# Tables loaded into the place of their low parts, five of the first unit's picks in float32, the tenth feature picked in every unit

## The edit

The tables are no longer loaded into four borrowed places. All ten are loaded as float32 into `raw`, which takes the same memory as `lo`; the low part is subtracted in place, over the raw table. In the first unit the ten picks go in the order 0, 5, 1, 6, 2, 7, 3, 8, 4, 9. Those of 0 to 4 use high and low parts as before. Those of 5 to 9 are products of the raw table with the one-hot matrix in float32, one product for a chunk instead of two, and the low parts of these five tables are made only while the second unit is picked. The tenth feature is picked in the first unit too, so that its two gathers fall away. TensorE begins with 30 products of zeros, and the wait for the identity matrix moves behind the first unit's picks. The zeros and the dense values of the first two units are loaded right after the weights.

```diff
-LAST_IN = range(1, UNITS)
+LAST_IN = range(UNITS)
...
+UNSPLIT = range(NP // 2, NP)
+FIRST_ORDER = [k for pair in zip(range(NP // 2), UNSPLIT) for k in pair if k < NP - 1 or 0 in LAST_IN]
+TABLE_ORDER = FIRST_ORDER + [k for k in range(NP) if k not in FIRST_ORDER]
+HIGH_ORDER = sorted(TABLE_ORDER, key=lambda k: TABLE_ORDER.index(k) + (3 if k in UNSPLIT else 0))
+PICKS = [(0, k) for k in FIRST_ORDER] + [(u, k) for u in range(1, UNITS) for k in range(NP) if k < NP - 1 or u in LAST_IN]
...
+        with nc.sbuf_tensor("raw", [128, ALL * DIM], F32) as raw:
+            pass
         lo = sb("lo", [128, ALL * DIM], F32R)
...
         def raw_of(k):
-            if k == NP - 1:
-                return zT[:, :, :].rearrange("p a b -> p (a b)")[:, 0:CHUNKS[k] * DIM]
-            half, at = raw_halves[k % RAW // 2], k % 2 * max(CHUNKS) * DIM
-            return half[:, at:at + CHUNKS[k] * DIM]
+            return raw[:, chunks_of(k)]
...
-                if RAW <= k < NP - 1:
-                    sp.wait_ge(lo_split, k - RAW + 1)
+                k = TABLE_ORDER[i]
                 sp.dma_start(raw_of(k), picked_tables[k]).then_inc(table_loaded[k], 16)
...
             def split_low(k):
-                dve.wait_ge(hi_split, k + 1)
+                dve.wait_ge(hi_split, HIGH_ORDER.index(k) + 1)
+                if k in UNSPLIT and k in FIRST_ORDER:
+                    dve.wait_ge(onehot_used, BUNCHES * (FIRST_ORDER.index(k) + 1))
                 part = chunks_of(k)
                 nc.vector.tensor_tensor(lo[:, part], raw_of(k), hi[:, part].bitcast(F32),
                                         ALU.subtract).then_inc(lo_split, 1)
...
+                    (u, k), part = PICKS[at // BUNCHES], at % BUNCHES
+                    if u == 1 and k in UNSPLIT and part == 0:
+                        split_low(k)
                     one_hots(at)
...
+                    unsplit = u == 0 and k in UNSPLIT
+                    if unsplit:
+                        pe.wait_ge(table_loaded[k], 16)
+                    elif u <= 1 and i % BUNCHES == 0:
                         pe.wait_ge(lo_split, k + 1)
...
+                        if unsplit:
+                            op = nc.tensor.matmul(bank[:, 0:UNIT], raw[:, part],
+                                                  onehot[:, i % RING, c, :].bitcast(F32), start=first, stop=last)
+                            continue
                         nc.tensor.matmul(bank[:, 0:UNIT], hi[:, part], onehot[:, i % RING, c, :], start=first, stop=False)
                         op = nc.tensor.matmul(bank[:, 0:UNIT], lo[:, part], onehot[:, i % RING, c, :], start=False, stop=last)
...
+            pe.wait_ge(zeros_ready, 1)
+            nothing = packed[:, :, :].rearrange("p i k -> p (i k)")
+            for _ in range(WARM):
+                nc.tensor.matmul(turned[:, 0:64], nothing[:, 0:128], nothing[:, 128:192], start=True, stop=True)
+            for i in range(len(FIRST_ORDER)):
+                picks(BUNCHES)
             pe.wait_ge(ident_loaded, 16)
-            for k in range(FIRST_PICK[1]):
-                picks(BUNCHES)
```

More of the change, by code:

```diff
@@ L23 @@
 ALL = sum(CHUNKS)
-PICKS = [(u, k) for u in range(UNITS) for k in range(NP) if k < NP - 1 or u in LAST_IN]
+UNSPLIT = range(NP // 2, NP)
[3 more added lines that the diff above has]
+PICKS = [(0, k) for k in FIRST_ORDER] + [(u, k) for u in range(1, UNITS) for k in range(NP) if k < NP - 1 or u in LAST_IN]
 BUNCHES = 2
@@ L31 @@
 RING = 3
+WARM = 30
 ID_SLOTS = 4
-RAW = 4
-LAST_SPLIT_AT = 30
 SLOTS = 10
@@ L179, in build @@
         hi_split, lo_split = sem("hi_split"), sem("lo_split")
-        dots_cleared = sem("dots_cleared")
+        zeros_ready, dots_cleared = sem("zeros_ready"), sem("dots_cleared")
         turned_filled, turned_copied = sem("turned_filled"), sem("turned_copied")
@@ L189, in build @@
         y_stored = [sem(f"y_stored{k}") for k in range(2)]
-        raw_halves = [pickedT[:, 1, :, :].rearrange("p f b -> p (f b)"), eT[:, 1, :, :].rearrange("p b f -> p (b f)")]
         def raw_of(k):
-            if k == NP - 1:
-                return zT[:, :, :].rearrange("p a b -> p (a b)")[:, 0:CHUNKS[k] * DIM]
-            half, at = raw_halves[k % RAW // 2], k % 2 * max(CHUNKS) * DIM
-            return half[:, at:at + CHUNKS[k] * DIM]
+            return raw[:, chunks_of(k)]
         def chunks_of(k):
@@ L276, in _ @@
             sp.dma_start(index[:, 1, :], by_tile[:, 1, :]).then_inc(index_loaded[1], 16)
[L277 to L281, removed]
-                if RAW <= k < NP - 1:
-                    sp.wait_ge(lo_split, k - RAW + 1)
+            ids_seen = 2
+            for i in range(2, NP):
+                while ids_seen < min(len(FIRST_ORDER), i + 1 if i < ID_SLOTS else i):
+                    load_ids(ids_seen)
+                    ids_seen += 1
+                k = TABLE_ORDER[i]
                 sp.dma_start(raw_of(k), picked_tables[k]).then_inc(table_loaded[k], 16)
-                if k == RAW - 1:
+                if i == ID_SLOTS:
                     sp.dma_start(index[:, 2:TILES, :], by_tile[:, 2:TILES, :]).then_inc(index_loaded[2], 16)
-            load_ids(NP - 1)
+            for i in range(ids_seen, NP):
+                load_ids(i)
             sp.dma_start(w1s[:, :, :], w1.rearrange("(a r) n -> r a n", a=PARTS)).then_inc(weights_loaded, 16)
@@ L292, in _ @@
             sp.dma_start(b2s[:, :], b2).then_inc(weights_loaded, 16)
-            for i in range(NP, len(PICKS)):
[L294 to L300, removed]
+            for part in range(1, PARTS):
+                r = PART_ROWS[part]
+                sp.dma_start(zT[r:128, part, :], zeros_in[0:128 - r, :]).then_inc(weights_loaded, 16)
+            load_dense(0)
+            load_dense(1)
+            for i in range(NP, len(PICKS)):
                 load_ids(i)
@@ L314, in _ @@
             act.dma_start(row_of[:, :], row_of_in).then_inc(row_of_loaded, 16)
-            act.dma_start(raw_of(0), picked_tables[0]).then_inc(table_loaded[0], 16)
-            act.dma_start(raw_of(1), picked_tables[1]).then_inc(table_loaded[1], 16)
+            for k in TABLE_ORDER[0:2]:
+                act.dma_start(raw_of(k), picked_tables[k]).then_inc(table_loaded[k], 16)
             act.dma_start(ident[:, :], ident_in).then_inc(ident_loaded, 16)
@@ L325, in copy_turned @@
                     act.wait_ge(dots_filled, RUNS * (n - 1))
-                if j == 0 and n == 1:
-                    act.wait_ge(lo_split, NP - 1)
                 act.wait_ge(turned_filled, NB * n + j + 1)
@@ L370, in copy_zT @@
                     act.wait_ge(layer_filled, MLP * (n // 2 - 2) + H1C)
-                if n == 0:
-                    act.wait_ge(lo_split, NP)
                 at = n % ZT_TILES * TILE
@@ L395, in _ @@
             nc.scalar.copy(numbers[:, 0:ALL], row_of[:, :]).then_inc(numbers_ready, 1)
-            split_high(0)
-            split_high(1)
-            for k in range(FIRST_PICK[1]):
-                if k + 2 < NP:
-                    split_high(k + 2)
+            split_high(HIGH_ORDER[0])
+            split_high(HIGH_ORDER[1])
+            for i in range(len(FIRST_ORDER)):
                 copy_picks(BUNCHES)
+                if i + 2 < NP:
+                    split_high(HIGH_ORDER[i + 2])
+            for i in range(len(FIRST_ORDER) + 2, NP):
+                split_high(HIGH_ORDER[i])
             for j in range(NB):
@@ L480, in _ @@
         def _(dve):
+            nc.vector.memset(packed[:, 0:FEATURES, :], 0.0).then_inc(zeros_ready, 1)
             nc.vector.memset(dots[:, :, :], 0.0).then_inc(dots_cleared, 1)
@@ L512, in _ @@
             at = 0
-            for k in range(FIRST_PICK[1]):
+            for k in FIRST_ORDER:
                 for part in range(BUNCHES):
+                    if at == 1 or part == 0 and at > 0 and PICKS[at // BUNCHES - 1][1] not in UNSPLIT and at > BUNCHES:
+                        split_low(PICKS[0 if at == 1 else at // BUNCHES - 1][1])
                     one_hots(at)
                     at += 1
-                split_low(k)
+            if FIRST_ORDER[-1] not in UNSPLIT:
+                split_low(FIRST_ORDER[-1])
             used = BUNCHES * FIRST_PICK[1]
@@ L523, in _ @@
                 while at < min(used + more + RING, BUNCHES_IN_ALL):
-                    if at == LAST_SPLIT_AT:
-                        split_low(NP - 1)
+                    (u, k), part = PICKS[at // BUNCHES], at % BUNCHES
+                    if u == 1 and k in UNSPLIT and part == 0:
+                        split_low(k)
                     one_hots(at)
@@ L553, in picks @@
                         pe.wait_ge(pick_copied, at - 1)
-                    if u <= 1 and i % BUNCHES == 0:
+                    unsplit = u == 0 and k in UNSPLIT
+                    if unsplit:
+                        pe.wait_ge(table_loaded[k], 16)
+                    elif u <= 1 and i % BUNCHES == 0:
                         pe.wait_ge(lo_split, k + 1)
```

## The computation

```python
e = jnp.stack([tbl_0[ids[:, 0]], ..., tbl_26[ids[:, 26]]], axis=1)   # 2048 x 27 x 128
...
dot = jnp.einsum('bnd,bmd->bnm', inputs, inputs)                      # inputs = e
flat = dot.reshape(inputs.shape[0], num_feas * num_feas)
z = flat[:, idx]                                                      # pairs i < j
...
h = jnp.concatenate([z, dense_ctx], axis=1)
h = jnp.maximum(h @ W_top1 + b_top1, 0.0)
h = jnp.maximum(h @ W_top2 + b_top2, 0.0)
y = h @ W_top3
```

## Where the time went without the edit

| | before |
|---|---|
| median of 3 runs | 368.83 us (367.83 to 369.58) |
| the profiled execution's own time | 368.54 us |
| its span in the profile | 366.6 us |
| TensorE busy | 339.2 us (93%) |
| VectorE busy | 228.2 us (62%) |
| ScalarE busy | 173.3 us (47%) |
| GpSimd busy | 261.5 us (71%) |
| chain that ended last | PE 78%, DVE 7%, issue 5%, POOL 4%, DMA 4% |

### Profiler output for the unedited kernel

How to read it: one execution, slowest core, us unless ns; L and a number is a source line. 1 busy time by engine, 2 the same in 40 slices (tenths; PEclk the granted TensorE clock), 3 DMA queues, 4 the chain that set the end, 5 groups by cost and what they waited for, 6 DMA issues and landing times.

```text
span 366.6 us, 13632 instructions
## 1 busy us (share of the span) xinstructions
PE 339.2 (93%) x6156; PEld 307.4 (84%) x6156; DVE 228.2 (62%) x201; ACT 173.3 (47%) x298; POOL 261.5 (71%) x278
## 2 busy tenths in 40 slices
PE   0855699999999999999999999999999999989987
PEld 0755699999899899989899899989899899957885
DVE  3799899889295665849385665939385665511010
ACT  3343155545443545445443545445443645464624
POOL 5777777777777777777777777777777777777700
PEclk9999899999999999999999999999999999999999
DMA  7989543443333333333333333333333342222100
GB/s 176 282 274 299 159 101 83 116 103 98 80 87 83 91 93 80 90 83 94 84 88 82 87 102 76 90 82 94 86 89 81 88 98 54 53 61 54 52 11 2
DMA packets 25693, 36.53 MB, mean 100 GB/s; under 512 B 8682, under 2 KB 19571, under 8 KB 25636
## 3 DMA queue, kind: packets, MB, share of 16 engines
q0 software_dynamic: 8768, 17.97, 19.5%
q1 hardware_dynamic: 16292, 16.53, 16.7%
q10 hardware_dynamic: 576, 1.16, 1.0%
HBM read 35.63 MB, written 0.01 MB: 97 GB/s over the span
## 4 chain that ended last, share of the span: by engine, by line
PE 78%; DVE 7%; issue 5%; POOL 4%; DMA 4%; ACT 2%; DVEq 0%; SPq 0%
PE pick L561 19%; PE pick L562 18%; PE layer L641 17%; PE dots L578 11%; PE turned L541 8%; DVE onehot L491 5%; POOL rows L240 4%; DMA ids_of<-in_picked_ids 3%; PE pick L641 2%; PE layer L603 1%; DMA rows<-in_tbl,index 1%; DVE lo L500 1%; ACT pickedT L343 1%; DVE pairs L508 1%; ACT packed L365 0%
## 5 line engine op out<-in xcount | busy, mean ns | idle before, releaser
L240 POOL DMA_INDIRECT rows<-in_tbl,index x272 | 259.4, 954 | 85.3 <-issue 80.5
L491 DVE TENSOR_TENSOR onehot<-ids_of,numbers 128x1024 fp32r<-128x1024 int32 (+1 forms) x158 | 192.8, 1262 | 92.1 <-PE pick L562 86.0
L561 PE MATMUL pick<-onehot,hi 128*128 128x256 f32 x662 | 173.0, 298 | 21.7 <-DVE lo L500 10.8
L562 PE MATMUL pick<-onehot,lo 128*128 128x256 f32 x662 | 165.3, 286 | 0.0
L561 PEld LDWEIGHTS pick<-onehot,hi 128*128 128x128 f32 x662 | 129.2, 195 | 25.5 <-issue 13.2
L562 PEld LDWEIGHTS pick<-onehot,lo 128*128 128x128 f32 x662 | 129.7, 196 | 0.2
L330 ACT COPY eT<-turned 128x512 f32<-128x512 f32 (+2 forms) x75 | 46.7, 623 | 51.9 <-PE turned L541 50.0
L343 ACT COPY pickedT<-pick 128x256 f32<-128x256 f32 x79 | 29.4, 372 | 58.2 <-PE pick L562 58.2
L578 PEld LDWEIGHTS dots<-eT 128*27 128x27 f32 x4096 | 43.4, 104 | 16.1 <-issue 6.9
L578 PE MATMUL dots<-eT 128*27 128x27 f32 x4096 | 52.0, 192 | 2.8 <-issue 1.4
L541 PE MATMUL turned<-ident,rows 128*128 128x128 f32 x257 | 43.4, 285 | 0.5 <-DMA rows<-in_tbl,index 0.5
(11 more groups left out here) (37 smaller groups left out, 95.0 us busy)
## 6 DMA issues: line engine op xcount, KB each, us to landing
ids_of<-in_picked_ids SPq DMA_DIRECT2D x79, 128.0 KB
rows<-in_tbl,index POOLq DMA_INDIRECT x272
eT<-in_picked SPq DMA_DIRECT2D x4, 512.0 KB, 6.8
pickedT<-in_picked ACTq DMA_DIRECT2D x2, 512.0 KB, 6.0
pickedT<-in_picked SPq DMA_DIRECT2D x2, 512.0 KB, 7.4
w1s<-in_w SPq DMA_DIRECT2D x1, 768.0 KB
pickedT<-in_picked SPq DMA_DIRECT2D x1, 640.0 KB, 4.0
zT<-in_picked SPq DMA_DIRECT2D x1, 640.0 KB, 6.7
```

The costliest lines, as they stand in the source:

```text
L240: pool.indirect_dma_start(rows[:, n % 2, a, :], None, all_tables[f], bass.IndirectOffsetOnAxis(ap=index[:, n, f:f + 1].bitcast(U32), axis= ...
L491: nc.vector.tensor_tensor(onehot[:, i % RING, 0:n, :], ids_of[:, at % ID_SLOTS, :].unsqueeze(1).to_broadcast([128, n, UNIT]), numbers[:, c ...
L561: nc.tensor.matmul(bank[:, 0:UNIT], hi[:, part], onehot[:, i % RING, c, :], start=first, stop=False)
L562: op = nc.tensor.matmul(bank[:, 0:UNIT], lo[:, part], onehot[:, i % RING, c, :], start=False, stop=last)
```

## Measured

Change in run time: +1.0%.

| | before | after |
|---|---|---|
| median | 368.44 us (4 runs, 367.83 to 369.58) | 372.55 us (4 runs, 371.79 to 373.47) |
| span of the profiled execution | 366.6 us | 370.5 us |
| TensorE busy | 339.2 us (93%) | 358.0 us (97%) |
| VectorE busy | 228.2 us (62%) | 231.1 us (62%) |
| GpSimd busy | 261.5 us (71%) | 262.6 us (71%) |

The ratio is 1.0103, with a 95% interval from 1.0076 to 1.0130: the kernel became 1% slower, where 0.7% faster was forecast.

A forecast was written before the change was run, and what follows sets the result against it. The prediction took the later of the gathers and TensorE to set the end; TensorE's gain would end in waiting, and two gathers fewer gave 368.8 - 2.5 = 366.3 us, 8 times in 10 between 364.0 and 368.5.

The forecast's parts named there:

- the sum: End of the kernel: 368.8 us less 2.5 us for two gathers gives 366.3 us.
- From a start near 9 us the ten picks end at 38 to 42 us.: TensorE's first stage: the picks end 4 to 8 us earlier, although they are one more.
- The 19 us for the float32 chunks and 9 us for the split ones: TensorE's first stage: 44 float32 chunks cost about 19 us at the late rate, 40 split ones about 9.
- VectorE needs some 31 us for its one-hots and five subtractions.: VectorE's work during the first stage: some 31 us, set beside TensorE's picks to time their end.
- GpSimd loses only the two gathers, 2.5 us.: GpSimd's row of gathers: two from the picked table fall away, 2 x 1.26 = 2.5 us.
- TensorE would then meet the gathers and wait for them: Late in the kernel: TensorE meets the gathers sooner and waits there; the rest of its lead is lost.
- What sets the end lies elsewhere.: Outside the first 46 us: gathers and TensorE arrive almost together near 329.6 us, and whichever is later decides.
- The rival: First stage: float32 chunks cost twice as much, stage ends near 64 us, kernel about 384 us; chance of slower 0.07.
- The smaller risks: TensorE slowing while waiting near 325 us, or unrestrained table loads holding up early gathers: 1 to 2 us each.

## Review

### Why the prediction was wrong

The kernel was forecast 2.5 us faster, at 366.3 us, and became 1% slower, at 372.55. The main cause is the 30 products of zeros at TensorE's start: they hold the engine from 1.29 to 14.11 us, while the first one-hot matrix and the first low part are ready at 8.64. Without them the kernel took 369.02 us, 3.5 less. The second cause is that the five subtractions left for the second unit come where VectorE has no room: without them it took 370.04 us, 2.5 less. Without zeros and late subtractions it took 366.88 us, 5.7 less, faster than the kernel before and 0.6 us from the forecast: these are the two terms that the sum lacked.

- **"From a start near 9 us the ten picks end at 38 to 42 us."** This step, the end of the first unit's picks, failed first. The zeros stood in the diff and had no term in the sum. Measured, each of their 60 records stepped by 0.218 us (13.06 us / 60), and the first pick started at 14.1 us instead of 9. The length was also too short: without zeros the picks ran from 8.9 to 43.9 us. The 19 us for the float32 chunks and 9 us for the split ones are TensorE's own steps at the fast rate. In the trace, three of the split picks begin 0.77 us late, when the low part comes, and the first picks go at the slow step.
- **"VectorE needs some 31 us for its one-hots and five subtractions."** Only the five subtractions of the first unit were counted. The other five had no term. They were moved to the second unit, where VectorE had been nearly full, with 1.6 us of idle time in 24: from 47.6 us it ran for 27 us without a gap, and the first tile's dot products were regrouped 4.4 us later than before. TensorE stood for 1.44 us waiting for a one-hot matrix and for 0.81 us waiting for what follows the regrouping.
- **"GpSimd loses only the two gathers, 2.5 us."** The size is right: with neither zeros nor late subtractions the last gather started at 343.5 us (346.7 before), and the kernel was 0.4% faster than before (0.2 to 0.6%). That TensorE would then meet the gathers and wait for them held only for 0.28 us, less than the 0.51 us before. In the changed kernel the saving is more than gone: five gathers were lengthened by 4.2 us together, one waited 1.97 us for TensorE's late turning of rows, the gathers of the first stage lost 0.9 us less than before, and the last started at 348.8 us. But this did not set the end, since TensorE was later still.
- **"What sets the end lies elsewhere."** The prediction let the pace of the gathers set the end, and TensorE's first stage count for nothing. That held only as long as TensorE was ahead of the gathers. In the kernel before the two arrived almost together, TensorE 0.5 us ahead. A first stage 1.45 us later and a stop in the second unit put TensorE behind: it turned the first regrouped tile 4.4 us later (at 76.77 us, 72.41 before), and the span ended 3.9 us later.
- **The rival: 384 us, if the first stage stays at its early step.** It did not come. From 16.4 us on, the picks stepped by 0.12 us for a product of 256 columns and 0.22 us for each of the two records of a float32 product, and the stage took 33.4 us. The rival took the slow step of two rows near 15 us for the step of the whole stage; the kernel before has 0.12 us from 19.1 to 39.6 us, with waits between the picks, and 0.21 us again for 3 us after a wait of 2.07 us.
- **The smaller risks, 1 to 2 us each.** The prediction also named a slower TensorE while it waits near 325 us, and early gathers held up by the loading of the tables. Neither shows: where TensorE still waited there the granted clock was 1.00 from 325 to 330 us, and in the changed kernel the gathers kept their step of 1.25 us while the tables were loaded, apart from the first one and those that met a subtraction.

By what way do the late subtractions cost? With the zeros there, comparisons of the same size in the place of the subtractions left the gathers of the second unit at full pace, and the kernel still took 373.45 us: VectorE's time is the cost. Without the zeros, subtractions gave 369.02 us, comparisons 368.69 and neither of them 366.88: there too VectorE's time alone explains nearly all of it. With the subtractions TensorE then also waited 0.35 us for a gathered row, so the lengthened gathers hold the kernel at nearly the same time; the 0.33 us between the two medians is within the noise. Whether VectorE could make more one-hot matrices while the zeros hold TensorE was not tried; it has three places for them and had filled those by 10.9 us.

### What to carry to other kernels

Give every new instruction in a diff a term of its own, also those that compute nothing: work put ahead of the first useful product is free only until the data of that product is there, here 8.6 us. A part that is "deferred" has to be costed at the place where it goes, by the busy share of its engine there and not over the whole span: VectorE was busy for 62% of the span and had no gap from 47.6 to 75 us. Where two engines reach the end almost together, a saving on the later one is worth no more than the time by which the other is ahead, while a delay counts as soon as it has used up the lead.

### What the runs showed of the hardware

**Thirteen microseconds of small products did not bring TensorE to its fast step.** The 60 records of 64 columns, each behind a load of 128 columns of weights, came one every 0.218 us without a gap, and the first picks after them still stepped by 0.213 us for 256 columns, which is 1.2 GHz. With ones in the place of zeros the 60 records took the same 13.06 us. The step then fell to 0.12 us. In the four kernels that begin with such products this came between 2 us and over 3.6 us after the first pick had begun; in the three without them, between 3.3 us and over 3.6 us. The granted clock of the profile does not show it: in the view of two stretches of 10 us, in which the number behind the busy times of the five engines is the granted clock, it stands at 1.00 in both.

```profile
0.00:10.00 10.00, 8.71 (x41) 8.71 (x42) 4.98 (x6) 2.56 (x3) 5.57 (x10) 1.00 0.74 185
10.00:20.00 10.00, 10.00 (x51) 9.66 (x51) 4.26 (x4) 2.36 (x3) 7.55 (x9) 1.00 1.04 298
```

A later fall does show: in the kernel before, where the step was 0.21 us again after a wait of 2.07 us that ended at 41.95 us, the granted clock was 0.83 from 40 to 50 us.

The Trainium skill, in "TensorE: Matmul & The Clock Gate", Part 1, says that sustained activity takes the array from 1.2 to 2.4 GHz. By that rule the zeros should have given the picks the fast step from the start; the trace does not agree for products of this shape, and the measurement decides.

**A subtraction with both inputs in SBUF holds up a gather.** Five gathers that ran into such a subtraction on VectorE took 1.39 to 2.12 us instead of 0.945; with comparisons of the same size, which read one input from PSUM, none was lengthened. The subtractions of the first stage did the same, in the kernel before too. In the kernels before and after, leaving out the very first gather (1.08 us), all fifteen lengthened gathers ended 0.81 to 0.83 us after the end of the subtraction that they had run into. A gather begun before a subtraction, or within 0.03 us of its start, took its 0.945 us. The Trainium skill, in "SBUF — State Buffer", section "Who interferes with whom", says that a VectorE instruction with two SBUF inputs contends with a GpSimd instruction that reads SBUF, and that one with at most one SBUF input does not, outside the two-port modes. The gathers read their row numbers from a tile in SBUF, and the traces agree, with 4.2 us for five subtractions against nothing for five comparisons.
